# Softplus from one table function, a third row buffer and wider attention transfers in a four-layer graph kernel

**Profile.** The page is one execution under the profiler, slowest core; times in us unless marked ns, Lnnn a source line. Parts: engine busy times, 40 slices in busy tenths (PEclk is TensorE's granted clock), DMA queues, the critical chain, the costliest instruction groups (busy, mean ns, idle before and its releaser), DMA issues.

```text
span 547.0 us, 7237 instructions; the slowest of 8 cores (532.0 to 547.0 us)
## 1 busy us (share of the span) xinstructions
PE 383.5 (70%) x2392; PEld 174.7 (32%) x2392; DVE 336.1 (61%) x804; ACT 334.0 (61%) x402; POOL 232.3 (42%) x238
## 2 busy tenths in 40 slices
PE   0382979999979779897745988962139789573135
PEld 0120222222233214221113755632026555352124
DVE  4441968888888998995995455286003620447743
ACT  2694699999977998997302975760116575322320
POOL 1070378697975456761953522221044240110110
PEclk9986989999989989999767996995659985658556
DMA  7869998949493821678100144035611730100000
GB/s 145 175 152 194 148 228 192 207 102 218 117 220 84 182 51 55 159 109 136 43 6 23 40 80 70 9 97 75 87 30 26 89 43 2 25 5 0 20 0 19
DMA packets 43476, 50.12 MB, mean 92 GB/s; under 512 B 15792, under 2 KB 37680, under 8 KB 42288
## 3 DMA queue, kind: packets, MB, share of 16 engines
q1 hardware_dynamic: 43440, 49.67, 45.7%
HBM read 45.72 MB, written 3.67 MB: 90 GB/s over the span
## 4 chain that ended last, share of the span: by engine, by line
PE 38%; issue 15%; DVE 13%; DMA 9%; POOL 9%; SPq 8%; ACT 7%; DVEq 0%; POOLq 0%; ACTq 0%
PE PS L773 10%; PE PS L755 10%; POOL f_gate L627 8%; PE PS L791 5%; PE PS L744 5%; DMA f_gauss<-in_adj 3%; DMA f_gauss<-hw_d 3%; DVE f_prod L1739 2%; SPq L452 2%; SPq L546 2%; PE PS L805 2%; DMA x<-in_x 2%; SPq L494 2%; PE PS L821 1%; ACT f_gauss L985 1%
## 5 line engine op out<-in xcount | busy, mean ns | idle before, releaser
L627 POOL TENSOR_TENSOR f_gate<-rfT,f_sq 128x512 f32<-128x512 f32 x128 | 160.5, 1295 | 101.4 <-DMA f_sq<-adj_sq 51.4
L755 PE MATMUL PS<-f_h,w_W2T 128*64 128x512 f32 x512 | 136.4, 653 | 31.8 <-DVE f_prod L1739 21.0
L1739 DVE SCALAR_TENSOR_TENSOR f_prod<-PS,c_b2two,f_gate 128x512 f32<-128x512 f32 x128 | 94.2, 747 | 27.1 <-PE PS L755 15.7
L1009 ACT ACTIVATE f_h<-PS,c_att_b 128x1024 f32<-128x1024 f32 x64 | 68.3, 1111 | 66.5 <-PE PS L773 63.1
L773 PE MATMUL PS<-f_gauss 32*128 32x128 f32 x1024 | 71.6, 322 | 34.6 <-issue 20.5
L773 PEld LDWEIGHTS PS<-f_gauss 32*128 32x128 f32 x1024 | 64.2, 221 | 64.5 <-issue 47.8
L744 PE MATMUL PS<-f_gauss,W1two 64*128 64x512 f32 x256 | 75.0, 669 | 9.8 <-ACT f_h L997 9.8
L997 ACT ACTIVATE f_h<-PS,c_b_less 128x1024 f32<-128x1024 f32 x64 | 70.3, 1098 | 14.6 <-PE PS L755 8.4
L1746 DVE TENSOR_REDUCE yT<-f_prod 128x16 f32<-128x1024 f32 x64 | 76.5, 1209 | 0.0
L643 POOL TENSOR_TENSOR f_gauss<-a_by_i,a_by_j 128x256 f32<-128x256 f32 x64 | 38.9, 633 | 87.3 <-PE PS L773 49.6
L1001 ACT ACTIVATE f_h<-f_h,c_one_less 128x1024 f32<-128x1024 f32 x64 | 73.5, 1149 | 2.1
(11 more groups left out here) (252 smaller groups left out, 381.0 us busy)
## 6 DMA issues: line engine op xcount, KB each, us to landing
f_sq<-adj_sq SPq DMA_DIRECT2D x64, 256.0 KB, 6.0
f_gauss<-in_adj SPq DMA_DIRECT2D x14, 1024.0 KB, 13.7
f_gauss<-hw_d SPq DMA_DIRECT2D x128, 64.0 KB
f_gauss<-in_adj SPq DMA_DIRECT2D x4, 512.0 KB, 8.0
hw_d<-b_xc SPq DMA_DIRECT2D x4, 256.0 KB, 2.6
hw_d<-b_sq SPq DMA_DIRECT2D x4, 256.0 KB, 4.4
x<-in_x SPq DMA_DIRECT2D x2, 256.0 KB, 6.8
att_d<-a_att SPq DMA_DIRECT2D x2, 256.0 KB, 2.0
```

Source lines behind the costliest of these rows:

```text
L627: GP.tensor_tensor(by_pair(gated(k)), rf, by_pair(SQ[q % SQ_BUFS][:, n % 2 * BANK:(n % 2 + 1) * BANK]), ALU.mult).then_inc(s_gate, 1)
L755: last = PE.matmul(post(m)[halves[graph], :], W["W2T"][:, halves[half]], H[n % H_BUFS][:, graph, :], start=True, stop=True)
L1009: A.activation(SI[p % SI_BUFS], PS[:, first:first + 2, :].rearrange("p b n -> p (b n)"), ACT.Silu, bias=cols["att_b1"][:]).then_inc(s_silu, 1)
L1739: V.scalar_tensor_tensor(PR[q % PR_BUFS][half][:, cols_of], post(m), b2two[:, half:half + 1], gated(m), AD, MU).then_inc(s_prod, 1)
```

**Starting point.**

| what | before |
|---|---|
| time, median of 3 runs | 548.68 us (544.3 to 549.78) |
| the profiled execution's own time | 548.76 us |
| its span, slowest core | 547.0 us (cores 532.0 to 547.0) |
| busy: PE, DVE, ACT, POOL | 383.5, 336.1, 334.0, 232.3 us |
| mean granted TensorE clock of the slowest core | 0.824 |

**Reference program.**

```python
def layer0(r, e, A, W1, b1, W2, b2, Wa, Wd1, bd1, Wd2, bd2):      # e = A = adj
    ssp = lambda x: jax.nn.softplus(x) - LN2
    g = jnp.exp(coeff * (e[:, :, :, None] - offsets) ** 2)         # 64 Gaussians for each pair
    h = ssp(jnp.einsum('bijg,fg->bijf', g, W1) + b1)
    Wf = (jnp.einsum('bijf,gf->bijg', h, W2) + b2) * A[:, :, :, None]
    y = jnp.einsum('bjf,bijf->bif', jnp.einsum('bjd,fd->bjf', r, Wa), Wf * A[:, :, :, None])
    y = ssp(jnp.einsum('bif,df->bid', y, Wd1) + bd1)
    return jnp.einsum('bid,ed->bie', y, Wd2) + bd2

def layer1(x, mask, ...):                                          # hyperbolic attention
    h = ...                                                        # tanh and artanh by node
    x_loc = logmap(h_i, h_j)                                       # for each pair (i, j)
    a = silu(concat(x_self, x_loc) @ att_w1.T + att_b1)
    adj_att = sigmoid(a @ att_w2.T + att_b2)
    support = sum_j(adj_att * x_loc * mask)
    ...                                                            # silu, tanh, artanh by node
# each layer: x = x + layer(relu(layernorm(x)), adj); layers 2 and 3 are small products with adj
```

**Modification.** Softplus is computed by one ScalarE function instead of exp followed by ln, in the 64 units and in `lead` of both groups; the shift that kept exp in range is gone, and with it its set-up on VectorE and ScalarE. ScalarE loads its function table by hand wherever the next function lies in another one. Attention has three buffers of rows instead of two; the third is the memory of the squared lengths of the first stage. The attention weights come back in 4 transfers of 32 columns instead of 8 of 16, and the VectorE step that uses them is two instructions that reorder them. All orders are new.

```diff
-OUTER_BUFS, SI_BUFS = 4, 4
+OUTER_BUFS, SI_BUFS, R_BUFS = 4, 4, 3
     "sp": (
-        "Q A M Q*3 A Q*3 A Q*5 A Q*5 A Q*4 A Q*4 b0 Q R*2 Q*4 b0*3 M R*2 b1 c0 R*2 b1*3 R*2 c1 d0 d1"),
+        "A Q M Q*2 A Q*3 A Q*7 A Q*3 A Q*5 A Q*2 b0 Q R Q R b0*3 Q*5 R M R b1 c0 R b1*3 R*3 c1 d0 d1"),
...
     "act": (
-        "X*2 E L E L S*2 E L G E L E L E L S E L G E L E L E L S E L G E L E L E L S E L G E L E L E L S E L G E L "
...
+        "X*2 E*4 S G E S G E*2 S G E*2 S G E*3 S G E*2 S G E*2 S G E*2 S G E*11 S G E*2 S G E*2 S G E a0 E S G a0*2 "
+        "E a0*2 E*4 a0 E a0 E S G S G b0*2 E b0*2 E b0*2 E*4 b0 E*14 T*2 c0 T*4 a1 T a1*2 T*2 a1*2 T*5 a1 T*2 a1 "
...
-    ROWS = [G[2][:, n * PAIRS // 2:(n + 1) * PAIRS // 2].rearrange("p (c u d) -> p c u d", c=A_BLOCKS, u=2)
-            for n in range(2)]
+    ROWS = [buf.rearrange("p (c u d) -> p c u d", c=A_BLOCKS, u=2)
+            for buf in (G[2][:, 0:PAIRS // 2], G[2][:, PAIRS // 2:PAIRS], SQUARES[:, 0:PAIRS // 2])]
...
-            n, g = tile % 2, group_of(tile)
-            if tile >= 2:
-                SP.wait_ge(s_pair, (tile - 1) * 8)
+            n, g = tile % R_BUFS, group_of(tile)
+            if tile >= R_BUFS:
+                SP.wait_ge(s_pair, (tile - R_BUFS + 1) * 8)
+            elif tile == 2:
+                SP.wait_ge(s_gate, 2 * UNITS)
...
-                    att = lanes.rearrange("(t c) x -> t (c x)", t=SIZES[g]).rearrange("t (n b m) -> n t b m", n=NODES, b=2)
-                    for b_of in range(2):
-                        first = 32 * b_of + BLOCK * j
-                        SP.dma_start(fat[halves[h], tiles_of(g), first:first + BLOCK], att[:, :, b_of, :]
-                                     ).then_inc(d_atin, 16)
+                    att = lanes.rearrange("(t c) x -> t (c x)", t=SIZES[g]).rearrange("t (n k) -> n t k", n=NODES)
+                    SP.dma_start(fat[halves[h], tiles_of(g), 2 * BLOCK * j:2 * BLOCK * (j + 1)], att).then_inc(d_atin, 16)
...
+        def table(name):
+
+            if loaded[0] != name:
+                A.preload_act_table_set(name)
+                loaded[0] = name
...
         def gauss(tile, h):
+            table("natural_log_exp_and_others")
...
-        def exps(n):
+        def softplus(n):
+            table("softplus")
             A.wait_ge(s_pre, n + 1)
             before(A, s_post, 2 * (n - H_BUFS + 1))
-            A.activation(H[n % H_BUFS][:], pre(n), ACT.Exp, bias=cols["b1_less"][:]).then_inc(s_exp, 1)
-
-        def logs(n):
-            A.wait_ge(s_exp, n + 1)
-            A.activation(H[n % H_BUFS][:], H[n % H_BUFS][:], ACT.Ln, bias=cols["one_less"][:]).then_inc(s_ssp, 1)
+            A.activation(H[n % H_BUFS][:], pre(n), ACT.Softplus, bias=cols["b1"][:]).then_inc(s_ssp, 1)
...
-            A.activation(LB[:, 0:width], line(num["w"], width), ACT.Abs, bias=cols["bd1"][:]).then_inc(b["labs"], 1)
-            A.wait_ge(b["labs"], g + 1)
-            A.activation(LB[:, 0:width], LB[:, 0:width], ACT.Exp, scale=-1.0).then_inc(b["lexp"], 1)
-            A.wait_ge(b["lexp"], g + 1)
-            A.activation(LB[:, 0:width], LB[:, 0:width], ACT.Ln, bias=1.0).then_inc(b["lln"], 1)
+            A.activation(LA[:, 0:width], line(num["w"], width), ACT.Softplus, bias=cols["bd1"][:]).then_inc(*takes(num["w"]))
```

More of the change, by code:

```diff
@@ L59 @@
 POST_BANK = 4
-GAUSS_SUM, SOFTPLUS_TOP, LN_LEAST = 2.6, 40.0, 2.0 ** -63
 BLOCK, A_BLOCK = 16, 8
@@ L238, in write_program @@
     Wd1 = [[sb(f"w_Wd1T{half}{graph}", [P, P]) for graph in range(2)] for half in range(2)]
-    W1two, W1 = sb("W1two", [P, P]), sb("W1", [P, NG])
+    W1two = sb("W1two", [P, P])
     WrlT, W3 = sb("WrlT", [P, 2 * P]), sb("W3", [P, 3 * P])
@@ L243, in write_program @@
     cols = {n: sb("c_" + n, [P, 1]) for n in ("b1", "bd1", "att_b1", "mlp_b1", "att_w2", "att_b2", "off",
-                                              "hb2", "shift", "b1_less", "one_less")}
+                                              "hb2")}
     rows = {n: sb("r_" + n, [P, P]) for n in ("bd2", "hb", "mlp_b2", "L2_b")}
@@ L247, in write_program @@
     by_a, by_m, upper = sb("by_a", [P, A_BLOCK]), sb("by_m", [P, BLOCK]), sb("i_upper", [P, BLOCK + 1])
-    less, less_f, off_i = sb("less", [P, P]), sb("less_f", [P, 2]), sb("i_off", [P, 1], I32)
+    less, off_i = sb("less", [P, P]), sb("i_off", [P, 1], I32)
     hb2, whb = sb("n_hb2", [P, GT]), sb("n_whb", [P, 1])
@@ L254, in write_program @@
     G = [sb(f"f_gauss{n}", [P, PAIRS]) for n in range(G_BUFS)]
-    SQ = [sb(f"f_sq{n}", [P, 2 * BANK]) for n in range(SQ_BUFS)]
+    SQUARES = sb("f_sq", [P, SQ_BUFS * 2 * BANK])
+    SQ = [SQUARES[:, n * 2 * BANK:(n + 1) * 2 * BANK] for n in range(SQ_BUFS)]
     H = [sb(f"f_h{n}", [P, 2, BANK]) for n in range(H_BUFS)]
@@ L269, in write_program @@
     x2_all, cs_all = sb("n_x2", [P, TILES]), sb("n_cs", [P, TILES])
-    LA, LB = sb("l_a", [P, COLS]), sb("l_b", [P, COLS])
+    LA = sb("l_a", [P, COLS])
     X, H1 = sb("x", [P, TILES, P]), sb("h", [P, TILES, P])
@@ L294, in write_program @@
     s_adj_first = sem("s_adj_first")
-    s_diff, s_gauss, s_pre, s_exp, s_ssp = sem("s_diff"), sem("s_gauss"), sem("s_pre"), sem("s_exp"), sem("s_ssp")
+    s_diff, s_gauss, s_pre, s_ssp = sem("s_diff"), sem("s_gauss"), sem("s_pre"), sem("s_ssp")
     s_post, s_gate, s_prod, s_sum = sem("s_post"), sem("s_gate"), sem("s_prod"), sem("s_sum")
-    s_rows, s_fixed = [sem(f"s_rows{n}") for n in range(2)], sem("s_fixed")
+    s_rows, s_fixed = [sem(f"s_rows{n}") for n in range(R_BUFS)], sem("s_fixed")
     s_outer = sem("s_outer")
@@ L300, in write_program @@
     s_fill, s_evac = sem("s_fill"), [sem(f"s_evac{n}") for n in range(N_BANKS)]
-    i_pool, i_dve, i_ident, i_less, i_shift = sem("i_pool"), sem("i_dve"), sem("i_ident"), sem("i_less"), sem("i_shift")
+    i_pool, i_dve, i_ident, i_less = sem("i_pool"), sem("i_dve"), sem("i_ident"), sem("i_less")
     i_zero = sem("i_zero")
@@ L314, in write_program @@
     b = {n: sem("b_" + n) for n in (
-        "labs", "lexp", "lln", "y1", "xc", "sq", "sum2", "msq", "ratio", "ln", "targ", "tanh",
+        "xc", "sq", "sum2", "msq", "ratio", "ln", "targ", "tanh",
         "c1", "hc", "h", "hsq", "lin", "n", "den", "q", "z", "lns", "T", "m", "U", "vt", "vp",
@@ L423, in write_program @@
     transfers = {
-        "w1": [(W1two[0:NG, :], t["W1T"]), (W1two[NG:P, :], t["W1T"]), (W1[:], t["W1"]), (cols["b1"][:], column(t["L0_gnn_b1"]))],
+        "w1": [(W1two[0:NG, :], t["W1T"]), (W1two[NG:P, :], t["W1T"]), (cols["b1"][:], column(t["L0_gnn_b1"]))],
         "hb": [(rows["hb"][:], across(t["L1_gnn_b_lin"]))],
@@ L741, in filters @@
             if n >= 2:
-                PE.wait_ge(s_exp, n - 1)
+                PE.wait_ge(s_ssp, n - 1)
             for graph in range(2):
@@ L762, in inputs @@
             tile, k = s // 4, s % 4
-            n = tile % 2
+            n = tile % R_BUFS
             if s == 0 and h == 0:
-                PE.wait_ge(s_exp, UNITS)
+                PE.wait_ge(s_ssp, UNITS)
             if k == 0 and h == 0:
-                PE.wait_ge(s_rows[n], (tile // 2 + 1) * 16 * 16)
+                PE.wait_ge(s_rows[n], (tile // R_BUFS + 1) * 16 * 16)
             PE.wait_ge(s_outer, 2 * s + 2)
@@ L843, in lead @@
             per_tile_and_bias(num["y"], g, lambda k: LA[:, k * P:(k + 1) * P], W["Wd2T"][:], rows["bd2"],
-                              lambda: PE.wait_ge(b["y1"], g + 1))
+                              lambda: taken(PE, num["w"]))
             yield
@@ L955, in pe_program @@
         PE.wait_ge(i_less, 1)
-        PE.wait_ge(i_shift, 1)
         PE.wait_ge(i_out, 1)
@@ L960, in pe_program @@
             for rows_at in halves:
-                end = PE.matmul(TWO[rows_at, P + 2 * half:P + 2 * half + 2], W["W2T"][:, halves[half]], less_f[:],
+                end = PE.matmul(TWO[rows_at, P + 2 * half:P + 2 * half + 2], W["W2T"][:, halves[half]], less[:, 0:2],
                                 start=True, stop=True)
@@ L978, in act_program @@
     def act_program():
+        loaded = [None]
+        def table(name):
+            if loaded[0] != name:
+                A.preload_act_table_set(name)
+                loaded[0] = name
         def squares(tile, h):
@@ L988, in gauss @@
             half = G[tile % G_BUFS][:, h * (PAIRS // 2):(h + 1) * (PAIRS // 2)]
+            table("natural_log_exp_and_others")
             A.wait_ge(s_diff, 2 * tile + h + 1)
             A.activation(half, half, ACT.Exp, scale=COEFF).then_inc(s_gauss, 1)
-        def exps(n):
+        def softplus(n):
+            table("softplus")
             A.wait_ge(s_pre, n + 1)
             before(A, s_post, 2 * (n - H_BUFS + 1))
-            A.activation(H[n % H_BUFS][:], pre(n), ACT.Exp, bias=cols["b1_less"][:]).then_inc(s_exp, 1)
-        def logs(n):
-            A.wait_ge(s_exp, n + 1)
-            A.activation(H[n % H_BUFS][:], H[n % H_BUFS][:], ACT.Ln, bias=cols["one_less"][:]).then_inc(s_ssp, 1)
```

(51 more changed lines are left out.)

**Estimate beforehand.** The prediction saw no single owner of the first stage (PE, ScalarE and VectorE all busy) and the surest gain in attention's SyncE queue. It summed 7 + 10 + 4 + 3 = 24 us to 525 us, range 510 to 540.

**Effect.** New time over old: 0.9531, so faster.

| what | before | after |
|---|---|---|
| time, median | 547.99 us (544.3 to 549.78, 4 runs) | 521.29 us (518.79 to 537.19, 4 runs) |
| ratio after / before | | 0.9531, 95% interval 0.9446 to 0.9616 |
| the profiled execution's own time | 548.76 us | 522.14 us |
| its span, slowest core | 547.0 us | 520.4 us |
| busy: PE, DVE, ACT, POOL | 383.5, 336.1, 334.0, 232.3 us | 381.6, 329.2, 303.0, 230.7 us |

Disturbed runs (here the 537.19 us) are left out of every ratio, but stand in the medians beside it.

The account below looks back on a forecast made before the run.

Parts of the forecast that it names:

- The queue: SyncE queue ahead of group 1's node-row store: fewer attention and row transfers, 2.5 + 7.2 us less issuing, counted as 10 us.
- The first stage: End of the first stage: ScalarE nets about 37 us less, mostly hidden behind PE and VectorE; 7 us off, including shorter matmul hops.
- The rival that I had put beside this: First stage: PE stands still through both table loads of each half tile, 36 us return, kernel 568 us; given little chance.
- The third row buffer: Attention: loads tile 2 before tile 0 is done; 3 us for the first four tiles, 1 us for the last four.
- The tail: Group 1, the chain ending last: halved attention transfers 2 us, one softplus replacing abs, exp, ln and two VectorE steps 1 us.

**Why the prediction was right in the sum, in part by luck, and wrong in two of its steps.**

**The cause.** Most of the gain comes from what stands ahead of the transfers of group 1 in the SyncE queue. (The tiles form two groups of four; tile 4 is the first of group 1.) Before, the store of that group's node rows was held up behind 8 attention transfers and 32 row transfers. With the attention part alone in the kernel before (three row buffers, four attention transfers, 16 row transfers ahead of the store) the kernel took 527.15 us beside 542.98 us, a ratio of 0.9736 (0.9618 to 0.9854); with that part undone in the kernel after, the ratio to before was 0.999 (0.9937 to 1.0043). On the median of the eight cores of a profiled execution, the stretch from the end of group 0's attention (the tanh of its attention weights) to the first matmul of tile 4 took 40.6 us in each of the kernels before and with softplus alone, 41.0 us with the attention part undone, and 25.7 to 26.5 us in each kernel that has it. The place in the queue by itself, one tile of rows moved behind the store in the kernel before, gave a ratio of 0.9853 (0.9745 to 0.9962) and 28.8 us.

**The queue: mechanism right, size too small.** I had put 10 us on it, from the time that issuing takes. Issuing did give that: from group 0's tanh to the store 23.5 us became 13.1. But from the store to the matmul 17.1 us also became 13.2. With half as many row transfers issued ahead of them the two transfers of the store landed sooner after their issue: the second, for which the next transfers wait, after 7.2 us instead of 11.6 on the median core. That term was left out; the step measured 14.3 us. Moving one tile of rows behind the store, with two buffers and eight transfers kept, gave 11.8 of them: from group 0's tanh to the store 15.7 us, from there to the matmul 13.0, and the landing after 7.2 us as well. So the earlier landing comes from the rows ahead of the store; that they delay it by being in flight with it is argued. The step from 8 to 4 attention transfers (5.1 to 2.5 us of issuing on the slowest cores) lies in the rest.

**The first stage: wrong.** I had taken 7 us off its end, because ScalarE, 39.4 of 41 us busy in the window from 82 to 123 us, would no longer be tight. The size on ScalarE was about right (334.0 to 303.0 us busy, 31 less where I had 37), but nothing of it reached the end of the stage. With softplus alone in the old orders its last product came at 282.1 us instead of 284.6 and the kernel's ratio was 0.9993 (0.9937 to 1.0048); with exp and ln put back under the new orders it came at 289.3 us, beside 289.1 with softplus. The idle time in front of ScalarE's activation grew from 14.6 us to 32.3 us (softplus alone) and 60.7 us (the kernel after), nearly all of it waits for PE. In the very window that I had gone by ScalarE is still busy for 35.7 us in the kernel after. PE, at 39.6 us, was as busy there before and VectorE, at 35.5 us, nearly so, and both kept all their work; and in the window from 41 to 82 us the DMA engines stand at a share of 1.01 before and after alike; which of the three sets the stage's pace was not tried by itself. The rival that I had put beside this, PE standing still through the table loads and the kernel at 568 us, did not come either. PE's own waits for ScalarE in front of its pre-activations, on the slowest cores before and after, grew by less than 1 us:

```profile
L744 PE MATMUL PS<-f_gauss,W1two 64*128 64x512 f32 x256 | 75.0, 669 | 9.8 <-ACT f_h L997 9.8
```

```profile
L743 PE MATMUL PS<-f_gauss,W1two 64*128 64x512 f32 x256 | 72.8, 665 | 11.5 <-ACT f_h L1005 10.1
```

**What the prediction did not price: the new orders.** They end the first stage 4.5 us later: its last product starts at 287.3 to 290.1 us in the four profiles with the new orders, and at 282.1 to 284.6 in the four with the old. At the 96th of the 128 products the kernel after is even 18 us behind (242 against 224 us on the median core). On its slowest core 10.4 us of this are one wait: VectorE does node work in one piece from 220.8 to 232.3 us, and PE stands still until the next product:

```profile
233.15 5.90 PE L754 MATMUL PS<-f_h,w_W2T 128*64 128x512 f32 x16 [10.38 <-DVE f_prod L1729]
```

But the node work of group 0 is then done early: on the median core its node rows are written at 235.3 us instead of 278.1. So the outer products of tile 0 start before the stage ends, and its matmuls run between the last ones of the first stage: the first of them starts 13.0 us ahead of the stage's last product, where before it came 5.2 us behind it. GpSimd's outer products, of the slowest core before and of the slowest core after, with the first and the last start at the end of the times:

```profile
L643 POOL TENSOR_TENSOR f_gauss<-a_by_i,a_by_j x64: 615/618/1067, 295.8 to 447.3; 128x256 f32<-128x256 f32 x64
```

```profile
L642 POOL TENSOR_TENSOR f_gauss<-a_by_i,a_by_j x64: 612/619/653, 252.5 to 420.8; 128x256 f32<-128x256 f32 x64
```

PE on the same two cores, before and after; L773 and L772 are the inputs of attention, L755 and L754 the messages of the first stage:

```profile
289.56 2.10 PE L755 MATMUL PS<-f_h,w_W2T 128*64 128x512 f32 x8
297.15 3.11 PE L773 MATMUL PS<-f_gauss 32*128 32x128 f32 x32 [5.49 <-POOL f_gauss L643]
```

```profile
286.47 1.08 PE L754 MATMUL PS<-f_h,w_W2T 128*64 128x512 f32 x4 [0.30 <-DVE f_prod L1729]
287.48 1.16 PE L772 MATMUL PS<-f_gauss 32*128 32x128 f32 x16
288.57 1.94 PE L754 MATMUL PS<-f_h,w_W2T 128*64 128x512 f32 x8
```

Before, PE stood still for 5.5 us until GpSimd's first outer product; after, no such wait is there. From the last product to group 0's tanh 73.2 us became 58.8, so the tanh comes 8.2 us earlier on the median core, and it does so in all four profiles with the new orders (347.1 to 352.6 us) against all four with the old (355.9 to 358.6). In the kernel's time it is less plain: 523.37 us (attention part, new orders, exp and ln kept) beside 527.15 us for the attention part in the old orders, on the same chip, with ranges that overlap. With the new orders and softplus but not the attention part, 6.9 us are still there at tile 4, 3.2 us at the end of the median core, and 1 us in the kernel's time (542.0 beside 542.98).

**The third row buffer: wrong in size.** I had given it 3 us in group 0 and 1 us in group 1. In the old orders the stretch from the last product to group 0's tanh took 73.4 us with three buffers and 73.2 with two; in the new ones 58.8 to 59.4 against 60.6, so 0 to 2 us. In group 1 no gain can be told: 62.4 us with two buffers before and 62.1 with three, while the kernel after alone gave 63.4 and 57.3 in two executions. No kernel had the third buffer as its only change.

**The tail: about right.** I had 3 us, 2 of them from halving the attention transfers of group 1 and 1 from the softplus by node. From group 1's tanh to the end the kernels with eight transfers took 75.6 to 77.8 us and those with four 71.7 to 75.2. The kernel after itself gained 1.6 us there (75.9 to 74.3). The two VectorE steps saved in `lead` were not separated.

So the 525 us held in part by luck: a first stage and a third buffer priced at 11 us together, of which little or nothing came, were made up by an underpriced queue (4 us) and by the orders, which had no term of their own; and the slowest core gained more (547.0 to 520.4 us) than the median one (535.2 to 515.5).

**What stays open** is where the lead of the new orders goes when the attention part is missing. The stretch from tile 4 to group 1's tanh then took 65.9 us instead of 62.4, at a lower granted clock (0.71 instead of 0.82 on the median core; next section but one). The kernel after itself had 0.73 there in one execution and 0.85 in another, so one execution does not tell whether the orders cause that clock.

**What to carry to other kernels.**

Where a profile shows an operand ready and its store issued much later, count what the issuing queue has to put out in between, and add what those transfers cost the small ones once both are in flight; moving one token of the queue may bring more than a faster engine. Before pricing the relief of one engine, look at the others in the same windows: if two more are nearly as busy, the freed time may come back, as here, as idle time in front of the relieved instruction. A stage that ends later can still be the better one if the work of the next stage has been started inside it.

**What the runs showed of the hardware.**

**A table switch cost little more than its load.** The timeline of ScalarE after:

```profile
100.77 1.91 ACT L997 ACTIVATE f_gauss<-f_gauss 128x2048 f32<-128x2048 f32 x1
102.70 1.28 ACT L982 ACT_TABLE_LOAD   x1
103.99 2.12 ACT L1005 ACTIVATE f_h<-PS,c_b 128x1024 f32<-128x1024 f32 x2
```

From the end of the Gaussian (102.68 us) to the start of the softplus (103.99 us) it is 1.31 us. (Two softplus back to back take 2.12 us, 0.11 less than twice 1.113, so a switch between two activations also gives up an overlap of about 0.1 us.) The Trainium skill, page "ScalarE: Activation LUTs", section "What ACT_TABLE_LOAD costs", gives about 1283 ns for the load and about 1380 ns more for a drain, 2.66 us for each switch; the load agrees with the 1283 ns of the profile, the drain does not show here, and the measurement decides.

**The same instructions took 57 or 66 us by the clock granted.** In one execution of the kernel after (the second one profiled), windows from the first matmul of tile 4 to the last tanh of group 1, on core 4 and on core 1:

```profile
372.64:429.20 56.56, 52.05 (x644) 33.61 (x644) 24.38 (x95) 41.44 (x60) 23.22 (x35) 0.88 0.40 51
```

```profile
377.48:443.10 65.62, 62.98 (x644) 39.41 (x644) 26.00 (x94) 41.33 (x56) 24.23 (x35) 0.69 0.32 44
```

Both have the same 644 PE records and PE is busy for 92% and 96% of the window; the mean granted clock is 0.88 on one and 0.69 on the other, a mixture of the two levels of 2.4 and 1.2 GHz, and the window is 9.1 us longer on the second. All eight cores do the same work, and five of them lay at 0.85 to 0.88, three at 0.69 to 0.73. A gain of a few microseconds ahead of this stretch can be covered by it, in the time of the slowest core above all.
